# Dense attention with the running maximum kept as one chain, its last unit in halves, and one operand of each join in PSUM

### What is the reference?

```python
s = jax.nn.sigmoid(x @ Ws)
vals, idx = jax.lax.top_k(s, TOPK)
...
scores = jnp.zeros_like(s).at[bi, ti, idx].set(vals)
q = (x @ Wq).reshape(b, t, H, DH).transpose(0, 2, 1, 3)
...
k, v = (kv[0], kv[1])
scale = DH ** (-0.5)
attn = jax.nn.softmax(jnp.einsum('bhid,bhjd->bhij', q * scale, k), axis=-1)
out = jnp.einsum('bhij,bhjd->bhid', attn, v)
proj = jnp.einsum('bhtd,hde->bhte', out, Wo) + bo[None, :, None, :]
return jnp.einsum('bhte,bth->bte', proj, scores)
```

### Which lines change?

The two interleaved running maxima (even and odd units, starting from copies of units 0 and 1) become one: unit 1 is compared with the copy of unit 0, units 2 to 6 with the running maximum. The last unit is done in two halves of 512 columns; the first half's result goes to the `lift` buffer in PSUM. The join, two operations before (1024 wide, then 512 wide, all operands in SBUF), is one of 512 that reads one half from PSUM. The reciprocals of the denominators go to PSUM (columns 8 to 11 of `x_ps`), and the multiplication by `s` reads them there. The copy of unit 1 now waits for a maximum, as the copies of units 2 to 7 did before, and the projection waits for that multiplication instead of the reciprocal.

```diff
-    N, PER_MAX = QUADS * UNITS, UNITS - 2
+    N, PER_MAX = QUADS * UNITS, UNITS
...
-        run, top = sc.sb("run", [128, 2, 2, CH]), sc.sb("top", [128, 2, CH])
+        run, top = sc.sb("run", [128, 2, CH]), sc.sb("top", [128, 2, CH])
...
-            return quad_of(it, g) * PER_MAX + max(g % UNITS - 1, 0)
+            return quad_of(it, g) * PER_MAX + (PER_MAX if g % UNITS == UNITS - 1 else g % UNITS)
...
                 def keep(it, g):
-                    if g % UNITS < 2:
+                    if g % UNITS == 0:
                         act.wait_ge(scored, unit(it, g + 1))
                     else:
                         act.wait_ge(maxed, maxima_through(it, g))
...
-                    if u < 2:
+                    if u == 0:
                         return
                     dve.wait_ge(scored, unit(it, g + 1))
-                    if u < 4:
-                        wait(dve, copied, unit(it, g - 1))
-                        other = P[:, (g - 2) % RING, :, :]
+                    if u == 1:
+                        wait(dve, copied, unit(it, g))
+                        dve.tensor_tensor(run[:, :, :], s_ps[:, g % SLOTS, :, :], P[:, (g - 1) % RING, :, :], ALU.max).then_inc(maxed, 1)
+                    elif u < UNITS - 1:
+                        wait(dve, maxed, quad_of(it, g) * PER_MAX + (u - 1))
+                        dve.tensor_tensor(run[:, :, :], s_ps[:, g % SLOTS, :, :], run[:, :, :], ALU.max).then_inc(maxed, 1)
                     else:
-                        wait(dve, maxed, quad_of(it, g) * PER_MAX + (u - 3))
-                        other = run[:, u % 2, :, :]
-                    dve.tensor_tensor(run[:, u % 2, :, :], s_ps[:, g % SLOTS, :, :], other, ALU.max).then_inc(maxed, 1)
+                        wait(dve, maxed, quad_of(it, g) * PER_MAX + (u - 1))
+                        reach(dve, spread, quad_of(it, g) - 1)
+                        dve.tensor_tensor(lift[:, g // UNITS % 2, :], s_ps[:, g % SLOTS, 0, :], run[:, 0, :], ALU.max).then_inc(maxed, 1)
+                        dve.tensor_tensor(run[:, 1, :], s_ps[:, g % SLOTS, 1, :], run[:, 1, :], ALU.max).then_inc(maxed, 1)
...
                     wait(dve, maxed, n * PER_MAX + PER_MAX)
-                    steps_done(dve.tensor_tensor(run[:, 0, :, :], run[:, 0, :, :], run[:, 1, :, :], ALU.max))
                     reach(dve, turned, n - 1)
-                    dve.tensor_tensor(top[:, g // UNITS % 2, :], run[:, 0, 0, :], run[:, 0, 1, :], ALU.max).then_inc(joined, 1)
+                    dve.tensor_tensor(top[:, g // UNITS % 2, :], lift[:, g // UNITS % 2, :], run[:, 1, :], ALU.max).then_inc(joined, 1)
...
-                    dve.reciprocal(rz[:, :], x_ps[:, 0:8:2]).then_inc(z_read, 1)
-                    wait(dve, z_read, n + 1, alone)
+                    dve.reciprocal(x_ps[:, 8:12], x_ps[:, 0:8:2]).then_inc(inverted, 1)
+                    wait(dve, inverted, n + 1, alone)
...
-                    steps_done(dve.tensor_tensor(w[:, quad % 2, :].unsqueeze(2), rz[:, :].unsqueeze(2),
-                                                 s[:, tile:tile + 4, bass.ds(head, 1)], ALU.mult))
+                    dve.tensor_tensor(w[:, quad % 2, :].unsqueeze(2), x_ps[:, 8:12].unsqueeze(2),
+                                      s[:, tile:tile + 4, bass.ds(head, 1)], ALU.mult).then_inc(z_read, 1)
```

More of the change, by code:

```diff
@@ L2310, in dense_attention @@
         psum, zs = sc.sb("psum", [128, 2, CH]), sc.sb("zs", [128, 2, CH])
-        rz, w = sc.sb("rz", [128, 4]), sc.sb("w", [128, 2, 4])
+        w = sc.sb("w", [128, 2, 4])
         o_sb = sc.sb("o_sb", [128, 2, CH])
@@ L2320, in dense_attention @@
         o_copied, y_ready, y_added = sc.sem("o_copied"), sc.sem("y_ready"), sc.sem("y_added")
-        own, alone, sp_waits, pool_waits = sc.sem("dve_step"), sc.sem("dve_waits"), sc.sem("sp_waits"), sc.sem("pool_waits")
+        inverted, alone, sp_waits, pool_waits = sc.sem("inverted"), sc.sem("dve_waits"), sc.sem("sp_waits"), sc.sem("pool_waits")
         act_waits, pe_waits = sc.sem("act_waits"), sc.sem("pe_waits")
@@ L2515, in _ @@
                 dve.memset(ones_f[:, :], 1.0).then_inc(cleared, 1)
-                steps_done = Steps(dve, own)
                 def maxima(it, g):
                     u = g % UNITS
-                    if u < 2:
+                    if u == 0:
                         return
                     dve.wait_ge(scored, unit(it, g + 1))
-                    if u < 4:
-                        wait(dve, copied, unit(it, g - 1))
-                        other = P[:, (g - 2) % RING, :, :]
-                    else:
-                        wait(dve, maxed, quad_of(it, g) * PER_MAX + (u - 3))
-                        other = run[:, u % 2, :, :]
-                    dve.tensor_tensor(run[:, u % 2, :, :], s_ps[:, g % SLOTS, :, :], other, ALU.max).then_inc(maxed, 1)
+                    if u == 1:
[4 more added lines that the diff above has]
+                        dve.tensor_tensor(run[:, :, :], s_ps[:, g % SLOTS, :, :], run[:, :, :], ALU.max).then_inc(maxed, 1)
+                    else:
+                        wait(dve, maxed, quad_of(it, g) * PER_MAX + (u - 1))
+                        reach(dve, spread, quad_of(it, g) - 1)
+                        dve.tensor_tensor(lift[:, g // UNITS % 2, :], s_ps[:, g % SLOTS, 0, :], run[:, 0, :], ALU.max).then_inc(maxed, 1)
+                        dve.tensor_tensor(run[:, 1, :], s_ps[:, g % SLOTS, 1, :], run[:, 1, :], ALU.max).then_inc(maxed, 1)
                 def join(it, g):
@@ L2565, in add @@
                     dve.wait_ge(y_ready, quad_of(it, g) + 1)
+                    wait(dve, z_read, quad_of(it, g) + 1, alone)
                     first_tile = (quad // CPB) * ST + (quad % CPB) * 4
@@ L2571, in add @@
                     ins.then_inc(y_added, 1)
-                PER_HEAD = 2 * QUADS
                 def emit(it, steps, limit):
                     first = isinstance(it, int) and it == 0
-                    if not first:
-                        steps_done.base, steps_done.k = it * PER_HEAD, 0
                     for g in steps:
```

### Where does the old version spend its time?

The page is one execution under the profiler, slowest core; times in us unless marked ns, Lnnn a source line. Parts: engine busy times, 40 slices in busy tenths (PEclk is TensorE's granted clock), DMA queues, the critical chain, the costliest instruction groups (busy, mean ns, idle before and its releaser), DMA issues. The chain is left out here.

```text
span 6943.0 us, 79257 instructions
## 1 busy us (share of the span) xinstructions
PE 4930.8 (71%) x21771; PEld 1688.9 (24%) x21771; DVE 5412.8 (78%) x6576; ACT 4606.9 (66%) x6443; POOL 1875.5 (27%) x1241
## 2 busy tenths in 40 slices
PE   5799997598478686333334878878867877878787
PEld 2233333232122121000001222222232322332322
DVE  5799993434667573998893999999937988988997
ACT  3566663334545356998993999999925666666665
POOL 0377770000200000000000000000005766766676
PEclk7899999798789797555556999999968888988998
DMA  0000000000221211000002233233212011011110
GB/s 18 26 1 0 0 0 17 15 0 4 87 54 31 44 39 28 0 0 4 0 0 82 38 41 44 38 41 43 42 17 46 16 31 31 15 31 23 24 30 13
DMA packets 205405, 176.48 MB, mean 25 GB/s; under 512 B 145522, under 2 KB 186750, under 8 KB 196830
## 3 DMA queue, kind: packets, MB, share of 16 engines
q1 hardware_dynamic: 205038, 172.33, 12.5%
HBM read 121.05 MB, written 51.23 MB: 25 GB/s over the span
## 5 line engine op out<-in xcount | busy, mean ns | idle before, releaser
L2183 DVE TENSOR_REDUCE cs_neg<-cs_s_ps 128x1 f32<-128x1024 f32 x1024 | 1185.4, 1215 | 76.8 <-PE cs_s_ps L2047 58.6
L2101 ACT ACTIVATE cs_E<-cs_s_ps,cs_neg 128x1024 f32<-128x1024 f32 x1024 | 1137.4, 1117 | 80.1 <-DVE cs_neg L2183 72.1
L2504 POOL TENSOR_TENSOR da_psum<-da_psum,da_P 128x1024 f32<-128x1024 f32 x384 | 951.0, 2477 | 372.7 <-ACT da_P L2469 339.0
L2469 ACT ACTIVATE da_P<-da_P 128x1024 f32<-128x1024 f32 x512 | 540.2, 1058 | 408.6 <-DVE da_P L2551 385.0
L2387 PE MATMUL da_s_ps<-da_q,da_k 64*128 64x512 f32 x2048 | 617.8, 716 | 60.8 <-ACT da_P L2465 43.8
L2465 ACT ACTIVATE da_P<-da_s_ps 128x1024 f32<-128x1024 f32 x512 | 520.9, 1023 | 203.8 <-DVE da_run L2530 98.5
L1474 PE MATMUL hypb_o_ps<-hypb_P,hypb_vq 128*32 128x512 f32 (+3 forms) x640 | 194.6, 933 | 608.4 <-DVEq L1865 404.8
L2551 DVE TENSOR_TENSOR da_P<-da_P,da_lift 128x1024 f32<-128x1024 f32 x512 | 599.4, 1212 | 0.0
L2047 PE MATMUL cs_s_ps<-cs_q,cs_k 64*128 64x512 bf16 x2048 | 402.2, 397 | 269.6 <-ACT cs_E L2101 232.0
L2397 PE MATMUL da_o_ps<-da_P,da_v 128*64 128x512 f32 x2048 | 531.6, 631 | 73.3 <-ACT da_P L2469 70.6
L2058 PE MATMUL cs_r_ps<-cs_E,cs_w 128*32 128x512 f32 x4096 | 552.9, 614 | 2.4 <-POOL cs_w L2143 0.9
(11 more groups left out here) (447 smaller groups left out, 9756.0 us busy)
## 6 DMA issues: line engine op xcount, KB each, us to landing
da_q<-qf SPq DMA_DIRECT2D x32, 512.0 KB, 8.9
da_k<-kf SPq DMA_DIRECT2D x32, 512.0 KB, 10.8
cs_q<-q_parts SPq DMA_DIRECT2D x384, 32.0 KB
cs_k<-k_parts SPq DMA_DIRECT2D x384, 32.0 KB
qf<-cs_side_sb SPq DMA_DIRECT2D x32, 256.0 KB, 3.4
kf<-cs_side_sb SPq DMA_DIRECT2D x32, 256.0 KB, 4.6
vf<-cs_side_sb SPq DMA_DIRECT2D x32, 256.0 KB, 5.0
da_v<-vf SPq DMA_DIRECT2D x16, 512.0 KB, 11.6
```

The lines of the kernel that those rows point to most:

```text
L2101: act.activation(E[:, seg.slot(t, E_RING), h, :], s_ps[:, seg.slot(u, RING, 2), :], ACT.Exp, bias=neg[:, g, j, h:h + 1], accum_out=z[:, g, ...
L2183: dve.tensor_reduce(neg[:, g, j, h:h + 1], s_ps[:, seg.slot(u, RING, 2), :], AX.X, ALU.max, negate=True).then_inc(maxed, 1)
L2469: act.activation(P[:, g % RING, :, :], P[:, g % RING, :, :], ACT.Exp).then_inc(exped, 1)
L2504: pool.tensor_tensor(psum[:, :, :], psum[:, :, :], P[:, g % RING, :, :], ALU.add).then_inc(pooled, 1)
```

### What were the times without the change?

| | |
|---|---|
| time, median of 3 runs | 6944.38 us (6929.59 to 6952.69) |
| the profiled execution's own time | 6944.92 us |
| span of the profile | 6943.0 us |
| granted TensorE clock, mean over the span | 0.847 |
| stretch of dense attention in the trace | 5234 to 6895 us |
| VectorE, busy share of the whole span | 78% |
| maximum of a unit (128x1024, PSUM and SBUF in), mean | 1218 ns |
| reciprocal of 4 columns (PSUM in, SBUF out), mean | 171 ns |
| GpSimd's addition of exponentials (128x1024, all in SBUF), mean | 2477 ns |

### What did the forecast say?

VectorE was taken to bound dense attention. Its work falls by 247 us, less 135 us of new idle time, plus 30 us of score waits back: 142 us saved, about 6803 us, 8 in 10 between 6735 and 6870.

### What happened to the run time?

Change in run time: -2.7%.

| | before | after |
|---|---|---|
| time, median | 6946.71 us (6929.59 to 6952.69) | 6756.85 us (6754.32 to 6760.69) |
| ratio, 95% interval | | 0.9731 [0.9713, 0.9749] |
| span of the profile | 6943.0 us | 6753.1 us |
| granted TensorE clock in dense attention | 0.90 | 0.98 |

The account below looks back on a forecast made before the run.

Parts of the forecast that it names:

- VectorE bounds the stage, and its work falls by 247 us: Dense attention: VectorE busy 1505.74 of 1661.00 us; 389 us of operations removed, 142 us added, about 247 us less work.
- The dear operations: Dense attention: 512-wide join (2521 ns) and four-column product (2181 ns) read as VectorE waiting for GpSimd at SBUF.
- All of that lies on the path: Dense attention: VectorE's work saved, about 247 us or 3.9 us a quad, was claimed to lie on the path.
- a wait of 135 us for ScalarE's copy of unit 0: Maximum of unit 1: VectorE stands idle about 2.1 us a quad, 135 us, until ScalarE has copied unit 0.
- 30 us of the waits for scores come back: Units 2 and 3: the 101.7 us wait for scores shrinks by a third as VectorE comes later, 30 us back.
- The strongest way to slower: Dense attention: single chain holds back slots, VectorE idles over 4 us a quad, ending near 6980 us; slower had chance 0.03.

### Why was the prediction right, and where a term was off?

The kernel went from 6946.71 to 6756.85 us. **The main cause is that VectorE's small operations with both inputs in SBUF no longer wait for GpSimd's additions, and that the two-step join, during which TensorE stood idle and lost its clock, is gone.** It is shown by the kernel before with only GpSimd's additions cut short: with every VectorE instruction as it was, the join's two operations took 1.23 and 0.69 us instead of 1.45 and 2.52, the product of four columns 0.17 instead of 2.13, the granted clock in the stage rose from 0.90 to 0.98, and the time was 6680 us (one run). In dense attention the change made VectorE busy 246 us less and idle 54 us more.

- *VectorE bounds the stage, and its work falls by 247 us.* Right: busy time fell by 246 us (1515.55 to 1269.60).
- *The dear operations (the join's two and the product of four columns) wait for GpSimd at SBUF.* Right, and shown by the run with GpSimd's additions cut short. In the kernel before, 62 of the 64 products ran into an addition, and each ended 0.02 to 0.03 us after it.
- *All of that lies on the path.* Right for the change as a whole only. Moving just the reciprocals to PSUM took the product from 2.13 to 0.16 us and saved nothing (6947.66 us, ratio 0.9997 [0.9983, 1.0012]): VectorE waited for TensorE's scores instead, 250.7 us against 101.7. With the rest of the change in place the same edit is worth 76 us. A sum of busy times does not tell this; the chain behind the join does.
- *The maximum of unit 1 brings a wait of 135 us for ScalarE's copy of unit 0.* Right: 132.7 us. That it is real time was shown by placing this maximum behind the step's reciprocal, product and reduction: the wait fell to 60 us and the kernel to 6685.88 us.
- *30 us of the waits for scores come back, because VectorE comes there later.* This is the term that was mis-sized. The waits for scores fell from 117.9 to 41.4 us, 77 us, and these 47 us more are the difference between the 142 us forecast and the 190 measured. The prediction took a third of the wait ahead of units 2 and 3; nearly all of it went. The sum had no term for TensorE's clock. In the kernel before, that wait hangs on the clock: of 63 quads, 53 had a lowered clock during the eight scores behind the join, and all 82 us of waiting ahead of unit 2's maximum lie in these (5 of them in the first quad, which the 117.9 us leave out); in the 10 at full clock VectorE waited 0.00 us. Two quads of the kernel before, one after the other, with the same idle time of TensorE, the first at full clock, the second not:

```profile
6031.61 0.65 PE L2406 MATMUL da_lift<-consts,da_top 128*128 128x128 f32 x4 [3.67 <-DVE da_top L2537]
6032.19 1.99 PE L2387 MATMUL da_s_ps<-da_q,da_k 64*128 64x512 f32 x8
6039.34 2.35 DVE L2530 TENSOR_TENSOR da_run<-da_s_ps,da_P 128x1024 f32<-128x1024 f32 x2
...
6056.01 0.65 PE L2406 MATMUL da_lift<-consts,da_top 128*128 128x128 f32 x4 [3.67 <-DVE da_top L2537]
6056.59 3.19 PE L2387 MATMUL da_s_ps<-da_q,da_k 64*128 64x512 f32 x8
6064.81 2.36 DVE L2530 TENSOR_TENSOR da_run<-da_s_ps,da_P 128x1024 f32<-128x1024 f32 x2 [1.00 <-PE da_s_ps L2387]
```

  After the change TensorE idles 0.49 us for the join, and 62 of 63 quads are at full clock. But VectorE also comes to unit 2 later: 9.0 us behind the end of the join (6041.06 against 6032.08), where it was 7.9 us (6039.34 against 6031.47). These 1.1 us alone would cover a wait like the second quad's, and by my estimate, taken off the wait of each quad before, 53 of the 82 us. So VectorE's later arrival was under-sized and the clock left out; how the 47 us divide between them was not taken apart. That the clock counts by itself is shown with the slow join kept: with the reciprocals in PSUM and five useless matmuls in TensorE's gap the kernel took 6873.16 us, with the reciprocals alone 6947.66.
- *The strongest way to slower, a single chain that holds the slots back so that VectorE idles over 4 us a quad,* did not come: idle time is 211 us, 3.3 us a quad. The chain alone made the kernel 96 us faster (6851.34 us).

The parts of the change, added one after the other: the single chain 96 us (6851.34 us); unit 7 in halves with the join's operand in PSUM 19 us (6832.66 us); the reciprocals in PSUM 76 us. The chain gains most, although by itself it does one full maximum more and brings the new wait, because it removes the first of two consecutive SBUF operations. With it gone the 512-wide join took 819 instead of 2521 ns with both inputs still in SBUF, and VectorE was busy 45 us less with the product, which came later into GpSimd's addition. So the PSUM operand of the join, without which I had expected no gain, was worth little once the chain was there.

How much of the chain's 96 us is the clock and how much the shorter join was not taken apart.

### What carries over to other kernels?

From this one kernel: look for small VectorE operations whose mean is far above their size and whose ends fall together with those of GpSimd's; put one input in PSUM, or see that they do not stand two in a row while GpSimd has work queued. Before counting the saved time, follow the chain that starts at the operation's result: a shorter operation that TensorE or ScalarE does not answer sooner only moves the wait. An operation that must wait for another engine goes behind the small work that is ready.

### What did the runs show of the hardware beyond that?

- The second of two consecutive VectorE operations with both inputs in SBUF waited for a whole GpSimd addition that had come up during the first (2.7 us in 58 of 64 quads). Without the first operation it took 0.69 us in 57 of 64 quads, and 2.3 us in five. In five quads of the kernel before, where the addition was already running, the first took 2.8 us and the second 0.69. So here the order of arrival decided which one paid.
- A product of four columns took 2131, 1425 or 1356 ns in three kernels that differ only in what stands around it; in most quads it started 0.1 to 0.2 us behind the start of GpSimd's addition in the first and 0.9 us in the others, and ended with it. It took 162 to 166 ns in those where it has one operand in PSUM or GpSimd's additions are short.
- Keeping TensorE busy during a slow join with matmuls that nobody reads made the kernel faster by some 75 us (6947.66 to 6873.16 us).
- The clock did not fall after every such gap: in the kernel before, TensorE idled about 3.6 us for the join in six of the ten quads that stayed at full clock.
- Two maxima in a row, the second waiting for the first one and reading its result, take 2.48 us a pair against 2.35 us for two independent ones. The pair of the kernel with the chain alone, and that of the kernel before:

```profile
6041.48 2.48 DVE L2530 TENSOR_TENSOR da_run<-da_s_ps,da_run 128x1024 f32<-128x1024 f32 x2
```

```profile
6044.90 2.35 DVE L2530 TENSOR_TENSOR da_run<-da_s_ps,da_run 128x1024 f32<-128x1024 f32 x2
```
